# Dense stage of a two-layer graph network: how the inverse softmax denominators reach the partitions of the context

## The chip, the cores and the metric

One core of a Trainium2 chip runs the whole program. The metric is the time of one execution on the device, in microseconds (us). Lower is better. The five engines are PE (matrix products), DVE (vector), ACT (scalar functions), POOL and SP; here SP only issues transfers. Each engine takes its own instructions strictly in order, and they meet through semaphores.

## What is computed

Sixteen graphs of 512 nodes with 384 features pass through two layers. The first is a graph attention layer with 12 heads, the second a masked softmax attention with 6 heads of 64. The change lies in the second:

```python
q = _heads(seq_inputs @ Wq + bq)
k = _heads(seq_inputs @ Wk + bk)
v = _heads(seq_inputs @ Wv + bv)
scores = jnp.einsum('bhqd,bhkd->bhqk', q, k) / np.sqrt(HEAD_SIZE)
bias = jnp.where(graph_mask, 0.0, NEG)[:, None]
probs = jax.nn.softmax(scores + bias, axis=-1)
ctx = jnp.einsum('bhqk,bhkd->bhqd', probs, v)
ctx = ctx.transpose(0, 2, 1, 3).reshape(seq_inputs.shape[0], seq_inputs.shape[1], H)
return ctx @ Wf + bf
...
h = jnp.maximum(_layernorm(x, axis=-1), 0.0)
x = x + _L0_gnn_ref(h, adj, L0_gnn_W, L0_gnn_b, L0_gnn_w_src, L0_gnn_w_dst, L0_gnn_H_w, L0_gnn_H_b)
h = jnp.maximum(_layernorm(x, axis=-1), 0.0)
x = x + _L1_gnn_ref(h, L1_gnn_Wq, L1_gnn_bq, L1_gnn_Wk, L1_gnn_bk, L1_gnn_Wv, L1_gnn_bv, L1_gnn_Wf, L1_gnn_bf, adj)
```

## The kernel before

The program has two stages, one after the other. `graph_phase` does the first layer up to its raw sums and leaves four arrays per batch in DRAM (`gate`, `h0`, `raw`, `hmean`). `dense_phase`, which alone is changed, finishes the first layer from them and does the whole second layer. The dense stage takes the time from about 911 us to the end.

**Slots and entries.** The dense stage is a software pipeline written out by hand. A slot holds work of four batches: `att` (scores, exponentials, probabilities), `f` (layer norm, transposes and projections of the next batch), `tail` (what is left of the batch before) and `pre` (the end of the first layer, two batches ahead). `run_slots_ahead` (line 78) calls `slot(att, f, tail, pre)` 19 times on each engine: three slots ahead of a loop, six rounds of two slots inside a hardware loop (`Fori`), and four behind it. Thirteen slots have both a `tail` and a `pre` (pre = batch 3 to 15). A slot has E = 12 entries, `e` = 0 to 11; entry e computes the scores of head pair g = e // 4 and row tile t = e % 4. In entry e the engines also turn and multiply the probabilities of four and five entries ago (`turn_prob`, `attend`; the lag is 4 or 5), so the third head pair of a batch is finished in the entries 0 to 5 of the next slot, where that batch is `tail`.

**The piece that changes.** The softmax is not normalised before the product with v. `exponentials` (line 1202) leaves the row sums in `den`, one per query, with the queries on the partitions; the context `ps_o` has the 2 x 64 features of the pair on the partitions and the queries along the free axis. So the 8 inverse sums per partition (2 heads x 4 tiles) must be turned and copied to 64 partitions each. For head pair g the steps are, with the lag behind the last exponential in entries:

- `invert` (DVE, lag 0, lines 1474 to 1485): reciprocal, a high part as fp32r (`CAST`), and the low part by subtraction, into columns 0 to 1 and 32 to 33 of `rdn_parts`.
- `turn_rdn` (PE, lag 1, line 1345): four 128 x 128 transposes into the PSUM bank `ps_m`.
- `turned_rdn` (ACT, lag 1, line 1185): copy to `rdn_rows`.
- `spread_rdn` (PE, lag 2, line 1358): one product with the 0/1 matrix `select`, again into `ps_m`.
- `spread_rdn` (ACT, lag 2, line 1190): copy to `context`.
- `scale_context` (DVE, lag 4, line 1487): `ps_o` times `context`. `context_hi` (ACT) and `context_lo` (DVE) follow with lag 5.

Lag 0 of the pairs g = 0, 1 and 2 falls in entry 4, entry 8 and entry 0 of the next slot.

**SP's order.** In each slot SP issues `load_parts(pre)`, which is four transfers (`gate`, `h0`, `raw`, `hmean`: 768, 768, 794 and 192 KB, lines 1012 to 1015), the adjacency (line 1032), the residual (line 1040), then `x` after a step of DVE (line 1020), the store of x1 after a step of POOL (line 1026), and `store(tail)` once DVE has done the last residual in entry 11 (line 1046). ACT takes the loads in entry 1:

```python
def lone_share(b):
    act.wait_ge(raw_in.sem, raw_in.done(b, 16))
    act.wait_ge(hmean_in.sem, hmean_in.done(b, 16))
    act.wait_ge(x1_done.sem, x1_done.done(b, 0))
    for t in range(NT):
        act.activation(guest[:, t], hmean[:, :], ACT.Copy, scale=raw[:, t, D + GH:D + GH + 1]
                       ).then_inc(share_done.sem, 1)
```

It stands in ACT's queue behind the exponentials of entry 1 and ahead of everything of entry 2. `evacuate` of ACT and DVE frees the banks `ps_p` that `turn_prob` of PE fills, one entry later. `front_norm` (ACT, entry 2) and `elu` (DVE, entry 5: two operations on 1536 columns) are long steps in the same queues.

Of the kernel before, what the change touches and what calls it, by code (L numbers as in the profile page):

```python
# [29 lines left out]
P = 128  # L30
# [40 lines left out]
class Transfers:  # L71
# [6 lines left out]
    def sem(self, batch):  # L78
        return self.sems[batch.parity]
# [729 lines left out]
def dense_phase(nc, x, parts, b_g, x1, adj, w_q, b_q, w_k, b_k, w_v, b_v, w_f, b_f, out):  # L809
    with ExitStack() as ctx:  # L810
# [15 lines left out]
        select = sb("select", [P, P], F32R)  # L826
# [25 lines left out]
        rdn = sb("rdn", [P, NT, 2])  # L852
        rdn_parts = sb("rdn_parts", [P, NT, P])
        rdn_rows = sb("rdn_rows", [P, N], F32R)
# [8 lines left out]
        select32 = flat_prob[:, 4 * KT * D:4 * KT * D + P]  # L863
# [56 lines left out]
        rhi_done = steps("rhi_done", APAIRS)  # L920
        rlo_done = steps("rlo_done", APAIRS)
        rT_ready = steps("rT_ready", APAIRS)
        rT_done = steps("rT_done", APAIRS)
        spread_ready = steps("spread_ready", APAIRS)
        spread_done = steps("spread_done", APAIRS)
# [68 lines left out]
        def _(sp):  # L994
            for s in (raw_in, gate_in, h0_in, x_in, hmean_in, x1_out, adj_in, res_in, out_stored):
                sp.sem_inc(s.sem, s.credit)
# [51 lines left out]

            def slot(att, f, tail, pre):
                if pre is not None:  # L1050
                    load_parts(pre)
                if f is not None:
                    load(f)
                if tail is not None:
                    load_residual(tail)
                if pre is not None:
                    load_x(pre)
                    store_x1(pre)
                if tail is not None:
                    store(tail)  # L1060
# [5 lines left out]
        def _(pool):  # L1066
            for s in (rstd_done, mask_done, res_biased, gate_done, feat_done, x1_done):
                pool.sem_inc(s.sem, s.credit)
            pool.memset(ident[:, :], 0.0).then_inc(const_made, 1)
            pool.memset(select32, 0.0).then_inc(const_made, 1)  # L1070
            pool.memset(minus_half[:, :], -0.5).then_inc(const_made, 1)
            pool.wait_ge(const_made, 3)
# [3 lines left out]
            halves = select32.rearrange("p (a e) -> p a e", a=2)  # L1076
            pool.affine_select(out=halves, in_=halves, compare_op=ALU.not_equal, fill=1.0,
                               base=0, pattern=[[-1, 2], [0, AE]], channel_multiplier=1).then_inc(const_made, 1)
            pool.wait_ge(const_made, 5)
            pool.affine_select(out=halves, in_=halves, compare_op=ALU.not_equal, fill=1.0,  # L1080
                               base=-32, pattern=[[-1, 2], [0, AE]], channel_multiplier=1).then_inc(const_made, 1)
# [65 lines left out]
        def _(act):  # L1147
            for s in (h1_done, hi_done, qk_hi, v_done, exp_done, probT_act, rT_done, spread_done, chi_done,
                      share_done, ex_done):
                act.sem_inc(s.sem, s.credit)  # L1150
# [3 lines left out]
            act.wait_ge(const_made, 6)  # L1154
            act.activation(select[:, :], select32, ACT.Identity).then_inc(const_hi, 1)
            act.wait_ge(consts_in, 16 * 5)
            act.wait_ge(const_lo, 6)
# [26 lines left out]

            def turned_rdn(b, g):
                act.wait_ge(rT_ready.sem, rT_ready.done(b, g + 1))
                act.wait_ge(spread_ready.sem, spread_ready.done(b, g))
                act.activation(rdn_rows[:, :], ps_m[:, :], ACT.Copy).then_inc(rT_done.sem, 1)

            def spread_rdn(b, g):  # L1190
                act.wait_ge(spread_ready.sem, spread_ready.done(b, g + 1))
                act.wait_ge(chi_done.sem, chi_done.done(b, g))
                act.wait_ge(clo_done.sem, clo_done.done(b, g))
                act.activation(context[:, :], ps_m[:, :], ACT.Copy).then_inc(spread_done.sem, 1)
# [33 lines left out]
            def slot(att, f, tail, pre):  # L1228
                for e in range(E):
# [33 lines left out]
        def _(pe):  # L1263
            for s in (hT_ready, qk_ready, v_ready, score_ready, probT_ready, av_done, rT_ready,
                      spread_ready, f_ready):
                pe.sem_inc(s.sem, s.credit)
            pe.wait_ge(const_made, 6)
            pe.wait_ge(const_hi, 5)
            pe.wait_ge(const_lo, 6)
# [75 lines left out]
            def turn_rdn(b, g):  # L1345
                pe.wait_ge(rhi_done.sem, rhi_done.done(b, g + 1))
                pe.wait_ge(rlo_done.sem, rlo_done.done(b, g + 1))


                entry = (NT * (g + 1) + 1) % E  # L1350
                products = sum(at < entry for at in PROJECT_AT)
                pe.wait_ge(spread_done.sem, spread_done.done(b, g))
                pe.wait_ge(res_done.sem, res_done.done(b, products - NT if g < APAIRS - 1 else 0))
                for t in range(NT):
                    mm = pe.transpose(ps_m[:, t * P:(t + 1) * P], rdn_parts[:, t], ident[:, :])  # L1355
                mm.then_inc(rT_ready.sem, 1)

            def spread_rdn(b, g):
# [232 lines left out]
```

## Time and profile before

| | |
|---|---|
| median of 3 runs | 2221.9 us (2216.71 to 2222.37) |
| the profiled execution, its own time | 2206.24 us |
| its span in the trace | 2204.5 us |
| mean granted clock of PE | 0.944 of full speed |
| PE busy | 1891.2 us (86%) |
| DVE busy | 1387.8 us (63%) |
| ACT busy | 1079.6 us (49%) |
| POOL busy | 452.0 us (21%) |
| DRAM read and written | 141.73 MB and 63.76 MB |

Busy time counts an engine's instructions, not its waits. In the timelines below a row gives the start and the duration in us from the start of the span, the engine, the line of the kernel, the operation with its output and inputs, and in brackets how long the engine had been idle and what ended that. "SPq" is SP issuing a transfer; its duration is that of the issue, not of the transfer. The profiled execution was 16 us faster than the median of the others.

### The profile page before, as it was taken

To read this page: it belongs to the slowest core of one execution; us is meant where nothing else is said; L and a number is where in the kernel's file an instruction comes from. 1 tells how busy PE (TensorE), PEld (TensorE's weight loads), DVE (VectorE), ACT (ScalarE), POOL (GpSimd) and SP (SyncE) were. 2 spreads that over 40 slices of the span, in tenths; PEclk is the share of its full clock that TensorE was granted. 3 is DMA by queue.
4 is the path that set the end of the run, shared out by engine and by line. 5 is a ranking of instruction groups with operands and counts; after the bars stand their busy time and mean duration, and the time that the engine had idled before them with its cause. 6 is when DMAs were issued, how large, how long until landed. Compare 5 with 4: busy or idle time off the path is not lost.

```text
span 2204.5 us, 34482 instructions
## 1 busy us (share of the span) xinstructions
PE 1891.2 (86%) x9984; PEld 1181.3 (54%) x9984; DVE 1387.8 (63%) x2830; ACT 1079.6 (49%) x2441; POOL 452.0 (21%) x192
## 2 busy tenths in 40 slices
PE   3998989898989899306998898999989988998997
PEld 2555555555555555104665565656556655665665
DVE  3777777777777777516665555665565656565554
ACT  3444444444444444114645654565556455555553
POOL 0000000000000000055414332432343244314100
PEclk9999999999999999758999999999999999999999
DMA  3233333333333332232221221222032312221101
GB/s 113 106 121 121 120 120 120 120 125 119 133 118 131 120 126 103 82 128 95 82 77 63 97 96 42 98 88 104 30 110 83 101 38 97 95 79 61 34 29 44
DMA packets 96328, 207.58 MB, mean 94 GB/s; under 512 B 9538, under 2 KB 71380, under 8 KB 96148
## 3 DMA queue, kind: packets, MB, share of 16 engines
q1 hardware_dynamic: 96148, 205.52, 26.4%
q8 instruction: 72, 1.18, 0.2%
q14 instruction: 108, 0.88, 0.1%
HBM read 141.73 MB, written 63.76 MB: 93 GB/s over the span
## 4 chain that ended last, share of the span: by engine, by line
PE 35%; ACT 6%; DMA 6%; issue 5%; DVE 3%; SPq 2%; POOL 1%; ACTq 0%; DVEq 0%; POOLq 0%
PE a_ps_f L1277 10%; PE a_ps_p L1328 6%; PE a_ps_o L1341 6%; PE a_ps_m L1277 6%; PE a_ps_s L1317 5%; DMA a_hmean<-hmean_scratch 4%; ACT a_prob L1208 2%; DMA a_raw<-raw_scratch 2%; DVE a_raw L1508 1%; ACT a_h L1163 1%; PE a_ps_m L1355 1%; PE a_ps_f L1284 1%; ACT a_hT_hi L1170 1%; ACT a_guest L1221 1%; DVE a_prob L1464 1%
## 5 line engine op out<-in xcount | busy, mean ns | idle before, releaser
L773 DVE SCALAR_TENSOR_TENSOR g_prob<-g_g_all,g_qb,g_adjT 128x512 f32<-128x512 f32 x768 | 515.1, 742 | 89.5 <-PE g_ps_o L642 87.3
L642 PE MATMUL g_ps_o<-g_prob,g_h 128*33 128x512 f32 x1536 | 382.4, 618 | 38.9 <-DVE g_prob L773 38.9
L1464 DVE CUSTOM_DVE_ANT_0 a_prob<-a_ps_s,a_mask 128x512 f32<-128x512 f32 x384 | 249.3, 687 | 164.6 <-PE a_ps_s L1317 162.9
L1208 ACT ACTIVATE a_prob<-a_prob,a_neg_max 128x512 f32<-128x512 f32 x384 | 273.9, 716 | 60.6 <-DVE a_neg_max L1464 58.8
L1214 ACT ACTIVATE a_probT<-a_ps_p 128x512 f32<-128x512 f32 x192 | 114.3, 595 | 248.4 <-PE a_ps_p L1328 248.4
L642 PEld LDWEIGHTS g_ps_o<-g_prob,g_h 128*33 128x33 f32 x1536 | 93.3, 113 | 258.5 <-issue 159.2
L1328 PE MATMUL a_ps_p<-a_ident,a_prob 128*128 128x128 f32 x1536 | 211.3, 281 | 16.6 <-ACT a_prob L1208 16.0
L1328 PEld LDWEIGHTS a_ps_p<-a_ident,a_prob 128*128 128x128 f32 x1536 | 165.9, 141 | 88.0 <-issue 80.0
L1341 PE MATMUL a_ps_o<-a_probT,a_v 128*64 128x512 f32 x768 | 208.0, 620 | 0.0
L1451 DVE SCALAR_TENSOR_TENSOR a_s_lo<-a_ps_f,a_b_cols,a_s_hi 128x512 fp32r<-128x512 f32 x96 | 72.0, 750 | 214.9 <-ACT a_s_hi L1177 211.3
L382 POOL TENSOR_TENSOR g_rstd<-g_mv,g_minus_half 128x4 f32<-128x4 f32 x16 | 23.6, 1473 | 789.2 <-DVE g_mv L693 773.2
L1284 PE MATMUL a_ps_f<-a_ident,a_h 128*128 128x128 f32 x192 | 35.2, 328 | 159.3 <-ACT a_h L1163 79.5
L1472 DVE COPY a_probT<-a_ps_p 128x512 f32<-128x512 f32 x192 | 131.7, 686 | 15.3 <-PE a_ps_p L1328 15.1
L520 ACT ACTIVATE g_oT<-g_ps_o 128x512 f32<-128x512 f32 x96 | 57.6, 600 | 155.2 <-PE g_ps_o L642 155.2
L1177 ACT ACTIVATE a_s_hi<-a_ps_f,a_b_cols 128x512 fp32r<-128x512 f32 x96 | 66.4, 692 | 132.4 <-PE a_ps_f L1277 106.3
L1277 PE MATMUL a_ps_f<-a_hT_hi,a_w_hi 128*128 128x512 f32 x288 | 121.7, 423 | 1.6 <-ACT a_hT_hi L1170 1.6
L1126 POOL TENSOR_TENSOR a_rstd<-a_mv,a_minus_half 128x4 f32<-128x4 f32 x16 | 16.3, 1019 | 498.5 <-DVE a_mv L1432 498.5
L1284 PEld LDWEIGHTS a_ps_f<-a_ident,a_h 128*128 128x128 f32 x192 | 26.7, 167 | 164.9 <-issue 90.4
L1277 PE MATMUL a_ps_f<-a_hT_hi,a_w_lo 128*128 128x512 f32 x288 | 114.1, 396 | 0.0
L1277 PE MATMUL a_ps_f<-a_hT_lo,a_w_hi 128*128 128x512 f32 x288 | 113.7, 395 | 0.0
L1317 PE MATMUL a_ps_s<-a_s_hi 64*128 64x512 f32 x384 | 98.0, 507 | 3.7 <-DVE a_neg_max L1464 3.7
L416 ACT ACTIVATE g_h<-g_xin,g_shift,g_rstd 128x384 f32<-128x384 f32 x64 | 40.3, 702 | 112.5 <-DVE g_shift L699 112.5
(159 smaller groups left out, 3856.4 us busy)
## 6 DMA issues: line engine op xcount, KB each, us to landing
g_g_all<-g_rows_scratch SPq DMA_DIRECT2D x96, 512.0 KB, 5.5
raw_scratch<-g_raw SPq DMA_DIRECT2D x16, 794.0 KB, 4.6
a_raw<-raw_scratch SPq DMA_DIRECT2D x16, 794.0 KB, 8.5
g_xin<-x SPq DMA_DIRECT2D x16, 768.0 KB, 6.2
h_scratch<-g_h SPq DMA_DIRECT2D x16, 768.0 KB, 3.3
gate_scratch<-g_gate SPq DMA_DIRECT2D x16, 768.0 KB, 3.3
a_gate<-gate_scratch SPq DMA_DIRECT2D x16, 768.0 KB, 5.6
a_h<-h_scratch SPq DMA_DIRECT2D x16, 768.0 KB, 7.4
```

Of the source, the lines that this page charges most:

```text
L642: pe.matmul(ps_o[pr % 2][64 * a:64 * a + GE + 1, :], h2[att.parity][:, m, h], prob[:, n % 8], start=m == 0, stop=m == NT - 1).then_inc(pro ...
L773: dve.scalar_tensor_tensor(out=prob[:, n % 8], in0=g_all[:, g_slot(b, pr) + a], scalar=qb[p][:, m, h:h + 1], in1=adjT[p][:, m], op0=ALU.ma ...
L1208: act.activation(tile, tile, ACT.Exp, bias=neg_max[:, h, t:t + 1], scale=-1.0, accum_out=den[:, h, t:t + 1]).then_inc(exp_done.sem, 1)
L1214: act.activation(probT[:, 2 * (n % 2)], ps_p[0][:, :], ACT.Copy).then_inc(probT_act.sem, 1)
L1277: mm = pe.matmul(out, lhs, rhs, start=n == 0, stop=n == len(terms) - 1)
L1284: mm = pe.transpose(bank("hT", k)[:, t * P:(t + 1) * P], h1[:, t, k * P:(k + 1) * P], ident[:, :])
L1317: mm = pe.matmul(ps_s[a][:, :], q[rows, g, cols], k[rows, g, :], start=i == 0, stop=i == 2)
L1328: mm = pe.transpose(ps_p[a][:, t * P:(t + 1) * P], prob[:, prob_slot(b, g, t, a), m * P:(m + 1) * P], ident[:, :])
L1341: pe.matmul(ps_o[64 * a:64 * a + AE, :], v[b.parity][:, m, AE * h:AE * (h + 1)], probT[:, 2 * (n % 2) + a], start=m == 0, stop=m == NT - 1 ...
L1451: dve.scalar_tensor_tensor(out=s_lo[i][:, g], in0=bank("qk", n)[:, :], scalar=b_cols[:, i, g:g + 1], in1=s_hi[i][:, g], op0=ALU.add, op1=A ...
L1464: dve.tensor_tensor_reduce(out=prob[:, prob_slot(b, g, t, a)], in0=ps_s[a][:, :], in1=mask[b.parity][:, t], scale=-1.0 / AE ** 0.5, scalar ...
L1472: dve.tensor_copy(probT[:, 2 * (n % 2) + 1], ps_p[1][:, :]).then_inc(probT_dve.sem, 1)
```

## The change

In DVE's `invert` the reciprocals now fill 8 columns of a 128 x 32 tile `rdn` (the others stay zero), and one block transpose turns its four 32 x 32 blocks into `rdnT`: rows 32i to 32i + 7 of `rdnT` hold the 8 inverse rows for the partitions 32i to 32i + 31. SP writes these four pieces (8 rows of 128 B each) to a small DRAM array `rdn_rows` of 8 x 128 numbers per pair, waits until they are there, and loads each head's 512 numbers back to 64 partitions of `rdn_all`, 2 KB per partition, 256 KB in all. `scale_context` reads that tile. The four transposes and the product of PE, the two copies of ACT, the cast and the subtraction of DVE, and the constant `select` with its making are gone, and so are PE's waits for `ps_m` around them. The core of the diff:

```diff
@@ sync engine
+            def spread_rdn(b, g):
+                sp.wait_ge(turned_done.sem, turned_done.done(b, g + 1))
+                sp.sem_inc(alone_sp, 1)
+                for i in range(NT):
+                    sp.dma_start(rdn_rows[g, :, 32 * i:32 * (i + 1)], rdnT[32 * i:32 * i + 2 * NT, :]
+                                 ).then_inc(rdn_out.sem, 16)
+                sp.wait_ge(ctx_done.sem, ctx_done.done(b, (0, -1, 1)[g]))
+                sp.sem_inc(alone_sp, 1)
+                sp.wait_ge(rdn_out.sem, rdn_out.done(b, 64 * (g + 1)))
+                sp.sem_inc(alone_sp, 1)
+                sp.dma_start(rdn_all[g % 2][:, :],
+                             rdn_rows[g, :, :].rearrange("(a o t) n -> a o (t n)", a=2, o=1).broadcast_to([2, AE, N])
+                             ).then_inc(rdn_in[g].sem, 16)
+
             def slot(att, f, tail, pre):
+                if tail is not None:
+                    spread_rdn(tail, APAIRS - 1)
                 if pre is not None:
                     load_parts(pre)
                 if f is not None:
                     load(f)
                 if tail is not None:
                     load_residual(tail)
+                if att is not None:
+                    spread_rdn(att, 0)
                 if pre is not None:
                     load_x(pre)
+                if att is not None:
+                    spread_rdn(att, 1)
+                if pre is not None:
                     store_x1(pre)
                 if tail is not None:
                     store(tail)
@@ scalar engine
-                    for step, lag in ((turned_rdn, 1), (spread_rdn, 2)):
-                        pair = pair_at(att, tail, e, lag)
-                        if pair is not None:
-                            step(*pair)
@@ tensor engine
-                    for step, lag in ((turn_rdn, 1), (spread_rdn, 2)):
-                        pair = pair_at(att, tail, e, lag)
-                        if pair is not None:
-                            step(*pair)
@@ vector engine
-                dve.wait_ge(rlo_done.sem, rlo_done.done(b, g))
-                dve.reciprocal(rdn[:, :, :].rearrange("p t a -> p a t"), den[:, 2 * g:2 * g + 2]
+                dve.wait_ge(turned_done.sem, turned_done.done(b, g))
+                dve.reciprocal(rdn[:, 0:2 * NT].rearrange("p (a t) -> p a t", a=2), den[:, 2 * g:2 * g + 2]
                                ).then_inc(rdn_done.sem, 1)
                 dve.wait_ge(rdn_done.sem, rdn_done.done(b, g + 1))
-                dve.wait_ge(rT_ready.sem, rT_ready.done(b, g))
-                dve.tensor_copy(rdn_parts[:, :, 0:2].bitcast(F32R), rdn[:, :, :]).then_inc(rhi_done.sem, 1)
-                dve.wait_ge(rhi_done.sem, rhi_done.done(b, g + 1))
-                dve.tensor_tensor(rdn_parts[:, :, 32:34], rdn[:, :, :], rdn_parts[:, :, 0:2], ALU.subtract
-                                  ).then_inc(rlo_done.sem, 1)
+                dve.wait_ge(rdn_out.sem, rdn_out.done(b, 64 * g))
+                dve.transpose(rdnT[:, :], rdn[:, :]).then_inc(turned_done.sem, 1)
 
             def scale_context(b, g):
-                dve.wait_ge(spread_done.sem, spread_done.done(b, g + 1))
+                dve.wait_ge(rdn_in[g].sem, rdn_in[g].done(b, 16))
+                dve.wait_ge(chi_done.sem, chi_done.done(b, g))
+                dve.wait_ge(clo_done.sem, clo_done.done(b, g))
                 dve.wait_ge(av_done.sem, av_done.done(b, 8 * (g + 1)))
-                dve.tensor_tensor(context[:, :], ps_o[:, :], context[:, :], ALU.mult).then_inc(ctx_done.sem, 1)
+                dve.tensor_tensor(context[:, :], ps_o[:, :], rdn_all[g % 2][:, :], ALU.mult).then_inc(ctx_done.sem, 1)
```

SP's queue at the start of the first slot in the loop, before the change (`a_h` is the tile `h0`, loaded from `h_scratch`; the rows without a transfer compute addresses):

```order
L1012 ISA [waits a_x1_done]
L1012 DMA a_gate<-gate_scratch 128x1536
L1013 DMA a_h<-h_scratch 128x1536
L1014 ISA
L1014 DMA a_raw<-raw_scratch 128x1588
L1015 ISA
L1015 DMA a_hmean<-hmean_scratch 128x384
```

and with the change:

```order
L1049 DMA rdn_rows_scratch<-a_rdnT 8x32 [waits a_turned_done]
L1049 DMA rdn_rows_scratch<-a_rdnT 8x32 x3
L1051 REGISTER_ALU
L1053 ISA [waits a_ctx_done]
L1055 DMA a_rdn_all<-rdn_rows_scratch 128x1x512 [waits a_rdn_out]
L1006 REGISTER_ALU
L1008 ISA [waits a_x1_done]
L1008 DMA a_gate<-gate_scratch 128x1536
L1009 DMA a_h<-h_scratch 128x1536
L1010 ISA
L1010 DMA a_raw<-raw_scratch 128x1588
```

The four loads of `pre` now stand behind the writes, a wait for them and the load of `rdn_all`.

PE's queue in entry 1 of the same slot, between the product with v and the first part of the values, before the change:

```order
L1341 MATMUL a_ps_o<-a_probT,a_v 64x512 [waits a_probT_dve]
L1346 REGISTER_ALU
L1353 REGISTER_ALU [waits a_spread_done,a_rlo_done,a_rhi_done]
L1355 MATMUL a_ps_m<-a_ident,a_rdn_parts 128x128 [waits a_res_done]
L1355 MATMUL a_ps_m<-a_ident,a_rdn_parts 128x128 x3
L949 REGISTER_ALU
L1277 MATMUL a_ps_f<-a_w_hi,a_hT_hi 128x384 [waits a_qk_lo,a_qk_hi]
```

and with the change:

```order
L1333 MATMUL a_ps_o<-a_probT,a_v 64x512 [waits a_probT_dve]
L944 REGISTER_ALU
L1269 MATMUL a_ps_f<-a_w_hi,a_hT_hi 128x384 [waits a_qk_lo,a_qk_hi]
L1269 MATMUL a_ps_f<-a_w_lo,a_hT_hi 128x384
L1269 MATMUL a_ps_f<-a_w_hi,a_hT_lo 128x384
```

The four transposes are gone, and nothing took their place on PE.

## Rows read from the trace of the kernel before

**Rows 1.** The page, busy time and share of the span of one engine.
```profile
PE 1891.2 (86%) x9984; PEld 1181.3 (54%) x9984; DVE 1387.8 (63%) x2830; ACT 1079.6 (49%) x2441; POOL 452.0 (21%) x192
```
**Rows 2.** The chain of waits in order of time: start, us, what.
```profile
1453.34 9.14 DMA a_hmean<-hmean_scratch
```
**Rows 3.** Waits of the dense stage: us in total, times, longest.
```profile
ACT a_guest L1221 <- DMA a_hmean<-hmean_scratch: 47.1, 13, 24.5
```
**Rows 4.** Timeline of SP, start of one slot.
```profile
1450.37 0.40 SPq L1046 DMA_DIRECT2D out<-a_res  x1
1451.05 0.37 SPq L1012 DMA_DIRECT2D a_gate<-gate_scratch  x1
...
1453.34 0.50 SPq L1015 DMA_DIRECT2D a_hmean<-hmean_scratch  x1
```
**Rows 5.** Timeline of ACT in the same slot, entries 1 and 2.
```profile
1462.56 2.15 ACT L1221 ACTIVATE a_guest<-a_hmean,a_raw 128x384 f32<-128x384 f32 x4 [2.58 <-DMA a_hmean<-hmean_scratch]
...
1466.50 0.58 ACT L1194 ACTIVATE a_context<-a_ps_m 128x512 f32<-128x512 f32 x1
```
**Rows 6.** Timeline of PE in the same slot.
```profile
1457.19 0.66 PE L1355 MATMUL a_ps_m<-a_ident,a_rdn_parts 128*128 128x128 f32 x4
1457.61 0.42 PE L1277 MATMUL a_ps_f<-a_w_hi,a_hT_hi 128*128 128x384 f32 x1
...
1462.30 0.50 PE L1360 MATMUL a_ps_m<-a_rdn_rows,a_select 128*128 128x512 f32 x1
1462.64 0.34 PE L1277 MATMUL a_ps_f<-a_w_hi,a_hT_hi 128*128 128x384 f32 x1
...
1471.88 1.09 PE L1328 MATMUL a_ps_p<-a_ident,a_prob 128*128 128x128 f32 x8 [1.86 <-ACT a_prob L1208]
...
1490.86 1.09 PE L1284 MATMUL a_ps_f<-a_ident,a_h 128*128 128x128 f32 x4 [4.79 <-ACT a_hT_hi L1170]
```
**Rows 7.** Timeline of DVE in the same slot, entry 0.
```profile
1452.58 0.19 DVE L1478 RECIPROCAL a_rdn<-a_den 128x8 f32<-128x8 f32 x1
1452.80 0.17 DVE L1482 CAST a_rdn_parts<-a_rdn 128x8 fp32r<-128x8 f32 x1
```
**Rows 8.** Timeline of SP in the graph stage: small transfers, and a DRAM round trip.
```profile
4.70 0.90 SPq L284 DMA_DIRECT2D g_wsd<-g_w_dst  x2
...
45.96 0.32 SPq L324 DMA_DIRECT2D g_rows_scratch<-g_g_row  x1
47.63 2.89 SPq L332 DMA_DIRECT2D g_g_all<-g_rows_scratch  x4
```
**Rows 9.** Windows: engines' busy time, then granted clock, DMA share, GB/s.
```profile
1457.00:1458.00 1.00, 1.00 (x8) 0.81 (x7) 1.00 (x3) 1.00 (x4) 0.40 (x1) 1.00 1.02 411
...
930.00:932.00 2.00, 0.00 (x0) 0.00 (x0) 0.00 (x0) 0.00 (x0) 0.00 (x0) 0.50 0.06 11
```
**Rows 10.** Transfers from 890 to 945 us: KB, median us from issue to landing.
```profile
a_bias<-g_b SPq DMA_DIRECT2D x1, 192.0 KB, 24.4
```
**Rows 11.** Timelines of SP, DVE and ACT, start of a slot behind the loop's branch.
```profile
1525.23 0.40 SPq L1046 DMA_DIRECT2D out<-a_res  x1
...
1529.73 0.20 DVE L1478 RECIPROCAL a_rdn<-a_den 128x8 f32<-128x8 f32 x1
...
1538.13 2.14 ACT L1221 ACTIVATE a_guest<-a_hmean,a_raw 128x384 f32<-128x384 f32 x4 [1.15 <-DMA a_hmean<-hmean_scratch]
```
**Rows 12.** Windows: PE behind its idle time of 4.79 us.
```profile
1490.80:1495.20 4.40, 4.34 (x15) 3.94 (x17) 1.58 (x3) 0.60 (x1) 4.24 (x2) 0.50 0.01 4
```
**Rows 13.** Timelines of DVE and ACT in the slot with pre = batch 3.
```profile
1077.14 0.19 DVE L1478 RECIPROCAL a_rdn<-a_den 128x8 f32<-128x8 f32 x1
...
1083.99 2.13 ACT L1221 ACTIVATE a_guest<-a_hmean,a_raw 128x384 f32<-128x384 f32 x4
```
**Rows 14.** Timeline of DVE in the last slot.
```profile
2176.10 0.19 DVE L1478 RECIPROCAL a_rdn<-a_den 128x8 f32<-128x8 f32 x1
...
2184.28 0.69 DVE L1490 TENSOR_TENSOR a_context<-a_ps_o,a_context 128x512 f32<-128x512 f32 x1 [1.28 <-PE a_ps_o L1341]
```

More of the change, by code:

```diff
@@ L851, in dense_phase @@
         den = sb("den", [P, AH, NT])
-        rdn = sb("rdn", [P, NT, 2])
-        rdn_parts = sb("rdn_parts", [P, NT, P])
-        rdn_rows = sb("rdn_rows", [P, N], F32R)
+        rdn = sb("rdn", [P, 32])
+        rdnT = sb("rdnT", [P, 32])
+        rdn_all = [sb(f"rdn_all{i}", [P, N]) for i in range(2)]
         context = sb("context", [P, N])
@@ L919, in dense_phase @@
         rdn_done = steps("rdn_done", APAIRS)
[L920 to L925, printed above, removed]
+        turned_done = steps("turned_done", APAIRS)
+        rdn_out = Steps(sem("rdn_out"), 64 * APAIRS)
+        rdn_in = [Steps(sem(f"rdn_in{g}"), 16) for g in range(APAIRS)]
         ctx_done = steps("ctx_done", APAIRS)
@@ L994, in _ @@
         def _(sp):
-            for s in (raw_in, gate_in, h0_in, x_in, hmean_in, x1_out, adj_in, res_in, out_stored):
+            for s in (raw_in, gate_in, h0_in, x_in, hmean_in, x1_out, adj_in, res_in, out_stored,
+                      rdn_out, *rdn_in):
                 sp.sem_inc(s.sem, s.credit)
@@ L1069, in _ @@
             pool.memset(ident[:, :], 0.0).then_inc(const_made, 1)
[L1070 removed]
             pool.memset(minus_half[:, :], -0.5).then_inc(const_made, 1)
[L1072 removed]
+            pool.wait_ge(const_made, 2)
             pool.affine_select(out=ident[:, :], in_=ident[:, :], compare_op=ALU.not_equal, fill=1.0,
                                base=0, pattern=[[-1, P]], channel_multiplier=1).then_inc(const_made, 1)
[L1076 to L1081, printed above, removed]
+            pool.wait_ge(const_made, 3)
             pool.wait_ge(consts_in, 16 * 5)
@@ L1147, in _ @@
         def _(act):
-            for s in (h1_done, hi_done, qk_hi, v_done, exp_done, probT_act, rT_done, spread_done, chi_done,
+            for s in (h1_done, hi_done, qk_hi, v_done, exp_done, probT_act, chi_done,
                       share_done, ex_done):
@@ L1153, in _ @@
                 act.activation(w_hi[i][:, :, :], stage[i], ACT.Identity).then_inc(const_hi, 1)
-            act.wait_ge(const_made, 6)
-            act.activation(select[:, :], select32, ACT.Identity).then_inc(const_hi, 1)
             act.wait_ge(consts_in, 16 * 5)
-            act.wait_ge(const_lo, 6)
+            act.wait_ge(const_lo, 5)
             def front_norm(f):
@@ L1263, in _ @@
         def _(pe):
-            for s in (hT_ready, qk_ready, v_ready, score_ready, probT_ready, av_done, rT_ready,
-                      spread_ready, f_ready):
+            for s in (hT_ready, qk_ready, v_ready, score_ready, probT_ready, av_done, f_ready):
                 pe.sem_inc(s.sem, s.credit)
-            pe.wait_ge(const_made, 6)
-            pe.wait_ge(const_hi, 5)
-            pe.wait_ge(const_lo, 6)
+            pe.wait_ge(const_made, 3)
+            pe.wait_ge(const_hi, 4)
+            pe.wait_ge(const_lo, 5)
             def split_product(out, pairs):
@@ L1343, in attend, with project @@
                               ).then_inc(av_done.sem, 1)
[L1345 to L1358, printed above, removed]
-                pe.wait_ge(rT_done.sem, rT_done.done(b, g + 1))
-                pe.matmul(ps_m[:, :], select[:, :], rdn_rows[:, :], start=True, stop=True
-                          ).then_inc(spread_ready.sem, 1)
-            def project(att, b, t):
+            def project(b, t):
                 pe.wait_ge(chi_done.sem, chi_done.done(b, APAIRS))
@@ L1367, in project @@
                 pe.wait_ge(res_done.sem, res_done.done(b, t))
-                if att is not None:
-                    pe.wait_ge(spread_done.sem, spread_done.done(att, (PROJECT_AT[t] - 2) // NT))
-                else:
-                    pe.wait_ge(spread_done.sem, spread_done.done(b, APAIRS))
                 cols = slice(t * P, (t + 1) * P)
@@ L1400, in slot @@
                         for t in projected_at(e):
-                            project(att, tail, t)
+                            project(tail, t)
             run_slots_ahead(pe, slot)
```

23 lines of the change are left out of this document (6 added, 17 removed).

## The prediction

> **What bounds the kernel now.** I read the page first. PE is busy 86% of the span [rows 1], so PE time looks like what counts, and the change takes work from PE. The chain of waits corrects that. Through the dense stage it runs over PE, but once in each slot it leaves PE for a transfer: 9.14 us of the load of `hmean` [rows 2]. The table of waits says the same from ACT's side: in the dense stage `lone_share` waited 13 times for that load, 47.1 us in all, 24.5 of them once at the start [rows 3], so 12 slots of the steady part waited 1.9 us each. Then the timelines of one slot, which begins with SP's store of the batch before at 1450.37. SP issues the first load at 1451.05 and the one of `hmean` at 1453.34 [rows 4]; ACT idles 2.58 us, starts `lone_share` at 1462.56 and is then busy without a gap up to the exponentials of entry 3 [rows 5]. PE waits for those, idle 1.86 us, until 1471.88 [rows 6]. So in the first third of each slot the end is set by when SP gets to issue the loads, not by PE. A second idle time of 4.79 us in entry 6 [rows 6] comes from DVE's and ACT's queues, from `elu` on. Behind it PE sets the pace up to the next store.
>
> **The change part by part.** A slot stands for one of the 12 steady slots that have a load and a tail.
>
> PE loses a turn and a spread per head pair. From the start of the turn to the next operation pass 0.42 us, for the spread 0.34 [rows 6], three of each per slot, 2.3 us. Not all of it counts. The pair of entries 1 and 2 lies ahead of the wait for the loads, and the spread of entry 6 ahead of the 4.79 us: cover, worth nothing. The turns of entries 5 and 9 and the spread of entry 10 are on the path: 1.2 us.
>
> ACT loses two copies per pair, 0.58 us each [rows 5], some 0.5 in a full queue. Two lie on the path: the one of entry 2, between `lone_share` and the exponentials for which PE waits, and the one of entry 6, ahead of the copy that ends PE's 4.79 us. 1.0 us. The other four run beside PE's products.
>
> DVE gives up a cast and a subtraction (0.17 us the cast [rows 7]) for a block transpose of 32 columns, which the trace does not show. The bounds are 0.17 us, as the cast, and 0.69, as DVE's operation on 512 columns [rows 14]; I take 0.2, since 32 columns are nearer to 8 than to 512. DVE's new waits cost nothing: `scale_context` stands four of twelve entries behind the transposition, some 25 us of a slot of 75 [rows 4, 11], and the way over DRAM takes less than 15 (below).
>
> SP pays for all of it. The hand-over of the third pair now stands at the head of the slot, in front of `load_parts`. It waits for DVE's entry 0: the reciprocal starts at 1452.58 [rows 7], the turned tile is there at about 1453.0. Four small writes follow at a pitch of 0.45 us (two in 0.90 [rows 8]); the last starts at 1454.4. From the start of a small write to the load that waits for it pass 1.67 us in the graph stage [rows 8], so the load of `rdn_all` is issued at 1456.1 and the first load of `pre` at 1456.6, where it was 1451.05: 5.5 us later. Queued behind on SP are also the adjacency and the residual. POOL takes them behind its steps on `raw`, and those move as a whole with `raw`, so they add nothing.
>
> Then the transfer itself: 128 pieces of 2 KB, 0.26 MB. At a full share of the 16 DMA engines they move 411 GB/s [rows 9], 25.7 each, so evenly spread it takes 0.6 us. But its source is written as 2 rows repeated 64 times, while the loads that reach 411 GB/s have 128 rows outermost. The dearest neighbour is the bias load of 192 KB, whose source is also repeated inside: 24.4 us to landing [rows 10], with a mean DMA share of 0.06, one engine's worth [rows 9]. On one engine ours would take 10.2 us, on two 5.1. I take two, as the pattern has two rows, and keep 0.6 and 10.2 as the ends. The Trainium skill, page "DMA: Bandwidth & Descriptors", section "Rules for kernel authors", says that an outermost dimension of c < 16, such as a leading broadcast of c copies, confines a transfer to at most c engines. By that rule it is 5.1 us and the sum below; by an even spread, the second rival.
>
> On those two engines the loads queue behind it. `gate`, `h0`, `raw` and `hmean` are 2.58 MB, 0.16 MB per engine, 6.3 us. To 5.1 + 6.3 = 11.4 us comes what is no transfer: before, store and loads (3.37 MB, 8.2 us at 411 GB/s) took 12.2 us from 1450.37 to 1462.56, so at most 4.0, and I take 2, as a busy engine hides the gaps between issues. `hmean` lands at 1456.1 + 13.4 = 1469.5 instead of 1462.56: 6.9 us later. In 5 of the 12 slots, behind the loop's branch, the reciprocal comes 4.50 us behind the store instead of 2.21, and `hmean` 12.9 instead of 12.2 [rows 11]; there it is 8.5. The mean is 7.6 us. ACT was already waiting, so all of it reaches PE.
>
> PE then idles some 8 us in entry 3. Behind its 4.79 us the granted clock was 0.50, the level of 1.2 GHz, for 4.4 us [rows 12]. Half of 4.4 is 2.2 us of PE time, most of it beside ACT's chain; I take 0.8 and keep 0 and 2.2 as ends.
>
> The sum per slot: 7.6 + 0.8 - 1.2 - 1.0 = +6.2, times 12 = +74. In the slot with pre = batch 3 the loads used to be issued long before it. Now they follow its own reciprocal at 1077.14, so `hmean` lands 16.9 us behind that, at 1094.0 instead of before 1083.99 [rows 13]; less the savings and other waits there, +7. Three slots have no load behind a hand-over and only gain, two of them 2.3 us and the one that starts up 1.0: -5.6. In the last slot the turned tile is there at 2176.5 [rows 14], the rows are back at about 2186.2 (3.0 for the writes, 1.0 for issue and start, 5.1, and 0.6 to land), where the multiplication was ready at 2184.28 less PE's 0.8: +2.7. Total 74 + 7 - 5.6 + 2.7 = +78. The profiled execution took 2206.24 us, hence 2284; the median of the runs shown is 2221.9, 16 us above it, and on that I set the forecast, 2300.
>
> **The rivals.**
>
> *The way over DRAM is hidden.* This is the other side. Its place is SP's queue: if the loads come late without PE noticing, what is left is PE's 0.76 us, three times a slot, 16 slots: -36, 2186 us. For it: the consumer stands four entries behind, and PE is 86% busy. The skill (same page and section) advises to issue a transfer early and wait for it late, which the change does for `rdn_all`; by that rule it costs nothing. Against: ACT waited for `hmean` in every steady slot [rows 3], and the loads stand behind it. The point from which it decides: `hmean` no more than 2.2 us later, the saving on the path. The small writes alone take longer. Chance 0.04.
>
> *All 16 engines share the load of `rdn_all`.* (0.26 + 2.58) MB at 411 GB/s are 6.9 us, plus 2 to 4: `hmean` at 1465.0 to 1467.0, 2.5 to 4.5 us later, 4.2 on the mean with the slots behind the branch. With 0.6 for the clock and -2.2 that is +2.6, times 12 = +31, and +4, -5.6, 0: 2251 us, between 2236 and 2265. For it: every large transfer of the steady part reaches the full share. Against: none of those has 2 rows outermost. Chance 0.20.
>
> *One engine takes it.* Another 5.1 us in 13 slots and the last: 2371 us. For it: the bias load. Against: that one has other patterns, 128 x 12 x 32. Chance 0.04.
>
> *It cancels.* An even spread with little overhead and early hand-overs, within 7 us of 2221.9, 0.02. That the change does not do what it says I exclude: in the order of instructions PE's five per pair are gone and SP's five are there.
>
> **How the numbers follow.** Forecast 0.70 (its own range 2275 to 2330, from 0 to 2.2 us for the clock and the overhead of 1 to 4 us), even spread 0.20, one engine 0.04, hidden 0.04, cancelled 0.02. A measurement of this kernel can tell 0.3%, 7 us, from no change. Faster 0.04, same 0.02, slower 0.94. The range from 2240 to 2340 holds the forecast with its bounds and most of the second case.
>
> **What would show it.** In the changed profile: (1) PE without its turn and spread, some 36 us less busy; (2) the first load of `pre` issued 5 to 6 us behind the store, not 0.7, with a row of four small writes between; (3) the load of `rdn_all` landing in 6 to 8 us; 3 to 4 would be the even spread, over 11 one engine; (4) ACT's wait for `hmean` up from 1.9 to some 9 or 10 us in each slot, and PE idle about 8 us in entry 3 at a clock that then falls; (5) no wait of `scale_context` for its transfer, but in the last slot. The forecast is wrong if ACT's wait has not grown, if the period of a slot (about 75 us) is not some 6 us longer, or if DVE waits for `rdn_in` in the steady slots.

## The result, and the profile after

The change makes the kernel slower: 2299.3 us is the median of four runs (2297.24 to 2303.74), against 2221.0 (2216.71 to 2222.37) for four runs of the kernel before on the same chip (the three of the table above and one more). The quotient of the two medians is 1.035; the ratio on record, with which everything below is compared, is 1.037 with a 95% interval from 1.035 to 1.039. The profiled execution took 2303.74 us, span 2302.0.

The page, busy time and chain by engine and by line:

```profile
PE 1881.2 (82%) x9744; PEld 1164.4 (51%) x9744; DVE 1357.4 (59%) x2781; ACT 1031.1 (45%) x2344; POOL 451.0 (20%) x189
...
PE 32%; DMA 10%; issue 7%; DVE 3%; ACT 3%; SPq 2%; POOL 2%; DVEq 0%; ACTq 0%; POOLq 0%
PE a_ps_f L1269 10%; DMA a_hmean<-hmean_scratch 8%; PE a_ps_p L1320 6%; PE a_ps_o L1333 6%; PE a_ps_m L1269 5%; PE a_ps_s L1309 5%; DMA a_raw<-raw_scratch 2%; DVE a_raw L1472 1%; DMA rdn_rows_scratch<-a_rdnT 1%; PE a_ps_f L1276 1%; ACT a_hT_hi L1178 1%; ACT a_guest L1218 1%; DVE a_prob L1429 1%; SPq L1049 1%; ACT a_prob L1205 1%
```

Every engine has less to do than before and the span is longer. A load of 192 KB, `hmean`, makes up 8% of the chain, where it made up 4%. PE lost 240 instructions and only 10 us of busy time [rows 1]; more on that below.

Waits of the dense stage (us in total, times, longest):

```profile
ACT a_guest L1218 <- DMA a_hmean<-hmean_scratch: 206.8, 15, 27.5
...
PE a_ps_p L1320 <- ACT a_probT L1211: 127.0, 13, 10.1
```

The first line answers to [rows 3]. ACT's wait for `hmean` grew from 47.1 to 206.8 us. Without the one long wait at the start (24.5 and 27.5) it went from 22.6 to 179.3 us, in 12 and 14 waits. The second line is the same time as PE sees it: 13 idle times of about 10 us ahead of `turn_prob`. Before, PE's waits for that copy came to 0.6 us.

SP's timeline at the head of a slot (start, us, engine line op, out<-in), which answers to [rows 4]:

```profile
1490.01 0.40 SPq L1042 DMA_DIRECT2D out<-a_res  x1
1492.83 1.32 SPq L1049 DMA_DIRECT2D rdn_rows_scratch<-a_rdnT  x4
1495.82 0.53 SPq L1055 DMA_DIRECT2D a_rdn_all<-rdn_rows_scratch  x1
1496.63 0.36 SPq L1008 DMA_DIRECT2D a_gate<-gate_scratch  x1
...
1498.16 0.40 SPq L1011 DMA_DIRECT2D a_hmean<-hmean_scratch  x1
...
```

The load of `gate` is issued 6.6 us behind the store, where it was 0.7. Between them stand the hand-over's wait for DVE, the four small writes, the wait for those to land and the load of `rdn_all`. Then ACT and PE in the same slot:

```profile
1511.46 2.13 ACT L1218 ACTIVATE a_guest<-a_hmean,a_raw 128x384 f32<-128x384 f32 x4 [12.28 <-DMA a_hmean<-hmean_scratch]
```

```profile
1514.13 1.97 PE L1320 MATMUL a_ps_p<-a_ident,a_prob 128*128 128x128 f32 x8 [9.87 <-ACT a_probT L1211]
```

`lone_share` starts 21.45 us behind the store, where it was 12.19 [rows 4, 5]: 9.3 us later. In the next slot, behind the loop's branch, it is 22.5 (store 1571.82, ACT 1594.30), 9.6 us later than the 12.9 before. PE idles 9.87 us in entry 3; before, its idle time there was none, and 1.86 us in entry 4 [rows 6]. The stores of eight slots in a row, 1490.01 to 2151.68, stand 82.7 us apart; before, the same eight (1450.37 to 2050.51) stood 75.0 apart. So a slot grew by 7.7 us. The same timelines, on the mean of the 12 steady slots, with the kernel of the first experiment below beside them:

| us, mean of 12 slots | before | changed | `loads_first` |
|---|---|---|---|
| store to `lone_share` | 12.47 | 21.82 | 12.34 |
| `lone_share` to PE's turn in entry 4 | 9.33 | 9.45 | 8.81 |
| that turn to the next store | 53.29 | 51.52 | 51.56 |
| the slot | 75.09 | 82.78 | 72.71 |

Windows show which resource that is (engines' busy time, then granted clock, DMA share, GB/s). The first line is the microsecond behind the issue of `rdn_all`, the next three the beginning of the loads in this slot, the fifth their end; the last two are a load of `rdn_all` in the middle of the slot, where nothing else is under way:

```profile
1496.00:1497.00 1.00, 1.00 (x5) 0.19 (x3) 1.00 (x3) 1.00 (x3) 0.99 (x1) 1.00 0.00 0
1497.00:1498.00 1.00, 1.00 (x7) 1.00 (x8) 1.00 (x4) 1.00 (x4) 0.03 (x1) 1.00 0.65 72
1498.00:1499.00 1.00, 1.00 (x8) 0.71 (x8) 0.54 (x2) 0.46 (x3) 0.00 (x0) 1.00 0.70 104
1499.00:1500.00 1.00, 1.00 (x11) 0.64 (x8) 0.23 (x1) 0.18 (x1) 0.00 (x0) 1.00 0.81 215
...
1510.00:1511.00 1.00, 0.00 (x0) 0.00 (x0) 0.00 (x0) 0.00 (x0) 0.04 (x1) 0.50 0.15 51
...
1528.00:1529.00 1.00, 1.00 (x5) 0.82 (x6) 0.99 (x2) 1.00 (x4) 0.00 (x0) 1.00 0.13 43
1530.00:1531.00 1.00, 1.00 (x7) 0.48 (x6) 0.03 (x1) 0.69 (x1) 0.00 (x0) 1.00 0.13 51
```

A share of 0.13 is two engines of 16, and 51 GB/s is two times 25.7. So the pattern of 2 rows repeated 64 times is carried by two engines. That load in the middle of the slot was issued at 1525.66, and its last bytes move between 1532 and 1533, some 7 us later. At 1510 the rate is again 51 GB/s at a share of 0.15, and PE, ACT and DVE are idle. No view shows single DMA engines; read with the last two lines, the slot waits for two that still work off the loads queued behind `rdn_all`.

### The profile page after: what moved, and what is told of

Same layout as the page of the kernel before. It is cut to its first block, busy times and chain, and to the rows that moved or that the text cites. A ratio compares the mean times of both kernels' runs of the same rounds, so it can differ in the third digit from the quotient of the medians.

```text
span 2302.0 us, 34141 instructions
## 1 busy us (share of the span) xinstructions
PE 1881.2 (82%) x9744; PEld 1164.4 (51%) x9744; DVE 1357.4 (59%) x2781; ACT 1031.1 (45%) x2344; POOL 451.0 (20%) x189
## 4 chain that ended last, share of the span: by engine, by line
PE 32%; DMA 10%; issue 7%; DVE 3%; ACT 3%; SPq 2%; POOL 2%; DVEq 0%; ACTq 0%; POOLq 0%
PE a_ps_f L1269 10%; DMA a_hmean<-hmean_scratch 8%; PE a_ps_p L1320 6%; PE a_ps_o L1333 6%; PE a_ps_m L1269 5%; PE a_ps_s L1309 5%; DMA a_raw<-raw_scratch 2%; DVE a_raw L1472 1%; DMA rdn_rows_scratch<-a_rdnT 1%; PE a_ps_f L1276 1%; ACT a_hT_hi L1178 1%; ACT a_guest L1218 1%; DVE a_prob L1429 1%; SPq L1049 1%; ACT a_prob L1205 1%
## 5 line engine op out<-in xcount | busy, mean ns | idle before, releaser
L1320 PE MATMUL a_ps_p<-a_ident,a_prob 128*128 128x128 f32 x1536 | 222.3, 291 | 129.8 <-ACT a_probT L1211 127.0
L1320 PEld LDWEIGHTS a_ps_p<-a_ident,a_prob 128*128 128x128 f32 x1536 | 174.7, 147 | 202.9 <-ACT a_probT L1211 135.0
L1333 PE MATMUL a_ps_o<-a_probT,a_v 128*64 128x512 f32 x768 | 217.9, 647 | 0.2
L1218 ACT ACTIVATE a_guest<-a_hmean,a_raw 128x384 f32<-128x384 f32 x64 | 34.1, 603 | 206.8 <-DMA a_hmean<-hmean_scratch 206.8
## 6 DMA issues: line engine op xcount, KB each, us to landing
a_raw<-raw_scratch SPq DMA_DIRECT2D x16, 794.0 KB, 12.7
```

Of the source, the lines that this page charges most:

```text
L1320: mm = pe.transpose(ps_p[a][:, t * P:(t + 1) * P], prob[:, prob_slot(b, g, t, a), m * P:(m + 1) * P], ident[:, :])
L1333: pe.matmul(ps_o[64 * a:64 * a + AE, :], v[b.parity][:, m, AE * h:AE * (h + 1)], probT[:, 2 * (n % 2) + a], start=m == 0, stop=m == NT - 1 ...
```

## The experiments

All ratios are to the kernel before, run on the same chip, whose median was 2211 to 2221 us there; "+29 us" is what such a ratio has above 1, times 2221. Since the chips differ by up to 10 us, an expected time is compared by its distance from the 2221 on which the expectations were set, not as it stands.

**loads_first.** Is it the place at the head of SP's queue, or the way over DRAM as such? The hand-over of the third pair moves behind the loads.

```diff
             def slot(att, f, tail, pre):
-                if tail is not None:
-                    spread_rdn(tail, APAIRS - 1)
                 if pre is not None:
...
                     load_residual(tail)
+                if tail is not None:
+                    spread_rdn(tail, APAIRS - 1)
```

> The changed kernel, with SP's hand-over of the third head pair moved behind the loads of pre, the adjacency and the residual, nothing else. Theory (the cost is the place of the hand-over in SP's queue, ahead of the loads): hmean lands where it did before the change, ACT waits for it 2 to 3 us per slot, and what is left is the work taken from PE and ACT, 2.2 us in each of 16 slots, less 3 us in the last: 2185 to 2200 us. Rival 1 (the extra traffic through DRAM costs, wherever it stands): 2270 us or more. Rival 2 (the wait of scale_context for its transfer): DVE waits for rdn_all in every slot, and the time stays near 2299.

Measured: 2179.0 us, ratio 0.986 (0.981 to 0.990), 32 us below the kernel before, where 21 to 36 were expected. SP's timeline, and ACT in that slot:

```profile
1438.44 0.40 SPq L1042 DMA_DIRECT2D out<-a_res  x1
1439.10 0.37 SPq L1008 DMA_DIRECT2D a_gate<-gate_scratch  x1
...
1443.59 4.76 SPq L1049 DMA_DIRECT2D rdn_rows_scratch<-a_rdnT  x4
1454.88 0.55 SPq L1055 DMA_DIRECT2D a_rdn_all<-rdn_rows_scratch  x1
```

```profile
1450.64 2.14 ACT L1218 ACTIVATE a_guest<-a_hmean,a_raw 128x384 f32<-128x384 f32 x4 [3.03 <-DMA a_hmean<-hmean_scratch]
```

`lone_share` starts 12.2 us behind the store again, as before the change. The writes now stand behind 3.6 MB of loads, and the load of `rdn_all` is issued 16.4 us behind the store instead of 5.8, with the same two rows outermost. In the steady slots that costs next to nothing (DVE waits for it 1.5 us in all); in the last slot DVE waits 9.0 us for it, against 5.0 in the changed kernel. The other changes are all still in. So one position in SP's queue is worth the difference of the two ratios, 0.051 or 114 us, and the rest of the change is worth -32 us. By the table above `lone_share` comes 9.5 us later in the changed kernel than here, which in 12 slots makes 114. Between the two profiled executions it is more, 126 us (2303.74 and 2177.93).

**even_spread.** The load of `rdn_all` in two transfers of 64 rows each, one per head, in the change's order.

```diff
-                sp.dma_start(rdn_all[g % 2][:, :],
-                             rdn_rows[g, :, :].rearrange("(a o t) n -> a o (t n)", a=2, o=1).broadcast_to([2, AE, N])
-                             ).then_inc(rdn_in[g].sem, 16)
+                for a in range(2):
+                    sp.dma_start(rdn_all[g % 2][AE * a:AE * (a + 1), :],
+                                 rdn_rows[g, NT * a:NT * (a + 1), :].rearrange("(o t) n -> o (t n)", o=1).broadcast_to([AE, N])
+                                 ).then_inc(rdn_in[g].sem, 16)
...
```

What is left out counts 32 on the semaphore `rdn_in` instead of 16.

> The changed kernel in its order, with the load of rdn_all written as two transfers of 64 rows each, one per head, so that the outermost dimension of each is 64 and not 2. Theory (on two engines the load takes 5.1 us, and the loads of pre queue behind it there): each new transfer runs at the full DMA share, hmean lands 4 to 4.5 us earlier in 13 slots, less 0.5 for the second issue: 2240 to 2255 us. Rival (the wait alone costs, the engines do not matter): 2295 to 2305.

Measured: 2259.2 us, ratio 1.021 (1.017 to 1.025), +46 us, where 19 to 34 were expected: `lone_share` came 3.4 us earlier than in the changed kernel on the mean of the 12 slots, not 4 to 4.5. Its trace has the two halves landing in 2.9 us (page section on DMA issues):

```profile
a_rdn_all<-rdn_rows_scratch SPq DMA_DIRECT2D x96, 128.0 KB, 2.9
```

With the same bytes on 64 rows outermost, `hmean` lands 8.9 us behind its issue instead of 12.7. The concentration on two engines costs 1.037 - 1.021, 36 us. The rest of the delay, the hand-over ahead of the loads, remains.

**both.** The two edits together.

> Both edits together: loads first, and the load of rdn_all on 64 rows per transfer. Theory: like loads_first, 3 to 5 us less by the last slot and by the residual that no longer queues: 2183 to 2197 us. Rival 1 (traffic): 2260 or more.

Measured: 2176.8 us, 0.983 (0.979 to 0.988), 37 us below the kernel before, as expected (24 to 38), and the same as `loads_first` within the intervals. Behind the loads no difference between the two ways of writing the load can be told in the total; in the last slot DVE waits 5.6 us for it instead of 9.0.

**before_wait.** The cost of the wait for DVE alone. The kernel before, with SP waiting at the head of the slot for the last of DVE's steps of the inversion, and nothing else.

```diff
             def slot(att, f, tail, pre):
+                if tail is not None:
+                    sp.wait_ge(rlo_done.sem, rlo_done.done(tail, APAIRS))
+                    sp.sem_inc(alone_sp, 1)
```

> The kernel before the change, with one wait of SP more: ahead of the loads of pre it waits for DVE's last step on the denominators of the third pair (entry 0). No transfer is added. Theory: the loads are issued 2.2 us later in 7 steady slots and 3.9 us later in 5, and some 5 us in the slot that starts the loop, and PE idles as much longer: +40 us, 2250 to 2270 us. Rival (the loads have slack, or the cost lies in the new transfers): 2219 to 2228.

Measured: 2239.7 us, 1.013 (1.009 to 1.017), +29 us, the lower end of what the theory expected (+40, from 29 to 49) and far above its rival (at most +7). The first load is issued 3.4 us later on the mean of the 12 slots, but `lone_share` starts only 2.5 us later, which in 12 slots makes the 29. `hmean` landed in 8.7 us from its issue instead of 9.2; that the store of `out` had drained by then would explain it and was not tried. ACT's wait grew from 47.1 to 76.2 us:

```profile
ACT a_guest L1224 <- DMA a_hmean<-hmean_scratch: 76.2, 14, 24.5
```

**round_trip.** The same wait, and then four small writes and the wait for their landing, without the load of `rdn_all`.

```diff
...
+                    for i in range(NT):
+                        sp.dma_start(g_rows[0, 0:8, 32 * i:32 * (i + 1)], ident[32 * i:32 * i + 8, 0:32]
+                                     ).then_inc(ghost_out.sem, 16)
+                    sp.wait_ge(ghost_out.sem, ghost_out.done(tail, 64))
+                    sp.sem_inc(alone_sp, 1)
```

> The kernel before the change with, ahead of the loads of pre, the wait for DVE's entry 0, four small writes (8 x 32 numbers each, from a constant tile) and the wait until they have landed; no load of rdn_all, and PE, ACT and DVE as before. It separates the round trip from the load behind it. Theory: to the 28 us of the wait alone come 3.0 us per slot for issues and landing in 13 slots, 39 us: 2272 to 2290 us. Rival (the writes overlap with the store of out and cost little): 2240 to 2255.

Measured: 2280.3 us, 1.032 (1.029 to 1.035), +71 us, just above the upper end expected (51 to 69). Beyond the wait for DVE, four writes of 1 KB and the wait for them cost 42 us, 3.2 in each of 13 slots. The timeline has them at 2.6 us from the first write to the next issue:

```profile
1564.23 1.32 SPq L1055 DMA_DIRECT2D g_rows_scratch<-a_ident  x4
1566.79 0.37 SPq L1013 DMA_DIRECT2D a_gate<-gate_scratch  x1
```

**ghost_two and ghost_even.** The transfer alone, without wait or writes: the kernel before loads 208 KB that nobody reads ahead of the other loads, as 2 rows repeated 64 times or as two transfers of 64 rows.

```diff
+            def ghost_load(b):
...
+                sp.dma_start(ghost[:, :],
+                             g_rows[0, 0:2, 0:416].rearrange("a (o n) -> a o n", o=1).broadcast_to([2, AE, 416])
+                             ).then_inc(ghost_in.sem, 16)
...
             def slot(att, f, tail, pre):
+                if tail is not None:
+                    ghost_load(tail)
```

> The kernel before the change, with one transfer more at the head of each slot with a tail, ahead of the loads of pre and without any wait for data: 2 rows of DRAM repeated 64 times each into an unused tile of 128 x 416 numbers (0.21 MB). It measures the disputed transfer by itself. Theory: it runs on 2 of 16 engines (DMA share 0.13), 106 KB each at 25.5 GB/s, 4.2 us, and holds back the loads by about as much and 0.5 for the issue: +50 us, 2260 to 2280 us. Rival (spread over all): 2225 to 2235.

> The same bytes as in ghost_two, at the same place, as two transfers with 64 rows outermost. Theory: full DMA share, 0.5 us of transfer and 1 us of issues in 12 slots: +10 to +18 us, 2231 to 2239 us. Rival (the bytes cost, not the number of engines): as ghost_two.

Measured: two engines 2250.6 us, 1.015 (1.012 to 1.018), +32 us; evenly spread 2226.3, 1.0035 (1.002 to 1.005), +8 us. Both are below what was expected (39 to 59, and 10 to 18), and their difference is the point: 24 us for 208 KB on two engines is 30 us for the 256 KB of `rdn_all`, beside the 36 of `even_spread`. In `ghost_two` the load of `hmean` takes 12.6 us to land, as in the changed kernel, and in `ghost_even` 9.4:

```profile
a_hmean<-hmean_scratch SPq DMA_DIRECT2D x16, 192.0 KB, 12.6
```

```profile
a_hmean<-hmean_scratch SPq DMA_DIRECT2D x16, 192.0 KB, 9.4
```

**after_share3.** Would it help to let ACT do `lone_share` later? The changed kernel with `SHARE_AT = 3` instead of 1.

> The changed kernel in its own order, with one number changed: ACT takes hmean in entry 3 instead of entry 1. Theory (the late loads cost because ACT, strictly in order, stands in front of them): hmean lands as late as in the changed kernel, some 21 us behind the store, but ACT gets there later and PE's idle time of 10 us in entry 3 goes; POOL's third step then ends some 4 us later than ACT's exponential of entry 4 wants it, so part stays: 2225 to 2260 us. Rival (the DMA engines or SP set the slot's length themselves): 2290 or more.

Measured: 2245.9 us, 1.016 (1.014 to 1.018), +35 us, inside what was expected (4 to 39). `hmean` lands as late behind its issue as in the changed kernel (13.0 us, 12.7 there), yet 47 us are back, so it was this wait of ACT, at this place of its queue, that carried the delay to PE. It is no cure:

```profile
ACT a_guest L1223 <- POOL a_raw L1107: 69.7, 16, 6.6
...
ACT a_guest L1218 <- DMA a_hmean<-hmean_scratch: 64.4, 14, 26.4
```

The wait for the load falls from 206.8 to 64.4 us, but the next operation on the same data waits 69.7 for POOL, 10.8 before.

**share2, share3 and before_share2.** `both` with `SHARE_AT` at 2 or 3, and the kernel before with 2, which shows whose gain it is.

```diff
-        SHARE_AT = 1
+        SHARE_AT = 2
```

> Both edits, and ACT's lone_share moved from entry 1 to entry 2, so that ACT meets the loads some 5 us later. Theory: the rest of ACT's wait for hmean (1 to 3 us per slot) goes, and with it 0.5 to 1.9 us of PE's idle time in entry 4; POOL's third step still finds its input: 2165 to 2185 us. Rival (ACT or POOL takes the place of the wait): no faster than both.

> Both edits, loads first and 64 rows outermost, with ACT's lone_share in entry 3 instead of 2 or 1. Theory: ACT's wait for hmean was already gone with entry 2, so nothing more is won, and POOL may wait for ACT: 2168 to 2182 us.

> The kernel before the change with ACT's lone_share in entry 2 instead of entry 1, nothing of the change. It tells how much of the fastest version is owed to the change. Theory: ACT's wait for hmean (1.9 us per slot) goes and PE's idle time in entry 4 (0.2 to 1.9 us, some 1 us on the mean) with it: 8 to 20 us less than the kernel before. Rival (that wait was covered by others): within 4 us of it.

Measured: `share2` 2173.9 us, 0.980 (0.977 to 0.983); `share3` 2167.1, 0.981 (0.979 to 0.983); `before_share2` 2219.6, 1.002 (1.000 to 1.004). By their ratios `share2`, `share3` and `both` (0.983) can't be told apart; `share3` ran on a chip on which the kernel before was faster too. In `share2` ACT's wait for `hmean` is gone but for the first, and what is won by it over `both` is within the intervals. Moving the step alone does nothing for the kernel before: it had been expected to gain 8 to 20 us, and that is refuted. Of the 2% by which `share2` and `share3` lie below the kernel before, `loads_first` has 1.4 and `both` 1.7, so most comes from the change itself, with its loads first.

## Why the prediction was right, and where it was not

**The mechanism** was the one forecast: SP's queue, not PE, pays. `loads_first` parts the measured +82 in two: with the hand-over behind the loads the change gains 32 us, and its place ahead of them costs 114. The pieces of the 114, each measured by itself, add up: the wait for DVE 29, the writes and their landing 42, the two engines 36, the issue and bytes of an evenly spread load 8 (`ghost_even`), together 115. The first two and the last were measured in the kernel before, beside PE's turns and spreads; that they cost the same in the changed kernel is assumed. By the intervals of the ratios a piece is known to within 4 to 11 us, so that the sum comes within 1 us is partly luck.

**The work taken away.** Forecast were 36 us of PE time and 2.2 us per slot on the path. By the table of the 12 slots, 0.5 us went between `lone_share` and PE's turn in entry 4 (9.33 to 8.81, in `loads_first`) and 1.8 from there to the store (53.29 to 51.52), together 2.3. The slot of `loads_first` is 2.4 us shorter than before, in 12 slots 29 us, where the ratio says 32. No run parts PE's share of it from ACT's. Of the page's PE time, though, only 10 us are gone instead of 36. In `loads_first`, where PE does the same work, it reads 1860.7 us, 30 below [rows 1]. The 20 between that and 1881.2 fit the products that ran at the lower clock behind the idle time: PE was busy 3.87 us at 0.50 in the slot shown below, half of it lost, which in 12 slots makes 23 (an estimate from that one slot). So the sign (1) that the prediction gave for its first step was misleading: busy time depends on the clock, and only `loads_first` shows the saving.

**DVE.** The transpose was forecast at 0.2 us and took 0.212 on the mean of 48:

```profile
L1447 DVE STREAM_TRANSPOSE a_rdnT<-a_rdn 128x32 f32<-128x32 f32 x48 | 10.2, 212 | 4.9
L1454 DVE TENSOR_TENSOR a_context<-a_ps_o,a_rdn_all 128x512 f32<-128x512 f32 x48 | 33.2, 691 | 6.4 <-DMA a_rdn_all<-rdn_rows_scratch 5.0
```

The second line is `scale_context`. Of its 48 executions one waited noticeably for its transfer, 5.0 us in the last slot, as forecast: there 11.1 us passed from the reciprocal (2271.50) to the multiplication (2282.64), 3.0 more than before [rows 14], forecast 2.7. By the Trainium skill, page "DMA: Bandwidth & Descriptors", section "Rules for kernel authors", a transfer is issued early and waited for late; for `rdn_all` the change does that, and this row agrees that, but for the last slot, it is hidden. The cost falls on the loads behind it.

**SP.** The first load was forecast 6.2 us behind the store and came 6.6 behind, with the load of `rdn_all` at 5.8 (forecast 5.7). The wait of ACT was forecast at 9 or 10 us per slot and was 12.28 in the slot shown.

**Two engines** were taken for `rdn_all` on the count of rows alone, against an even spread at 0.20. The windows show the share of 0.13 at 51 GB/s, and 7 us from issue to the last bytes, inside the 6 to 8 forecast. The same page and section of the Trainium skill says that an outermost dimension of c below 16 keeps a transfer on at most c engines; the trace agrees for c = 2, by the share and by the 36 us that `even_spread` gets back.

**The step that missed** is the size of the delay of `hmean` behind that transfer. From the issue of `rdn_all` to `lone_share` 13.4 us were forecast: 5.1 for `rdn_all` on its two engines, 6.3 for their part of the loads, and 2 "as a busy engine hides the gaps between issues", with 4.0 as the upper bound. It took 15.3 on the mean of the 12 slots (15.6 in the one shown, 1495.82 to 1511.46), so that last term is 3.9 us, nearly twice what was chosen and at the bound. `lone_share` came 9.35 us later on the mean instead of 7.6. Part of the term is seen in the windows: no bytes move before 1497, 1.2 us behind the issue, and the next 3 us move 391 KB, which take 1.0 us at the 411 GB/s of [rows 9]. It is not peculiar to the two engines: in `even_spread`, whose load and the loads behind it are 6.9 us by their bytes, 12.0 us passed from the first issue of `rdn_all` to `lone_share`, 5.1 beyond the bytes, some 0.5 of them for the second issue. So what failed is the choice of 2 below a bound of 4.0, on the assumption that a busy engine hides the gaps: nearly the whole bound was there. What makes up the rest of the term stays open.

**The clock** was forecast to cost 0.8 us of the path per slot. PE did run at 0.50 of full speed for some 5 us behind its idle time (windows, columns as above):

```profile
1508.00:1513.00 5.00, 0.00 (x0) 0.00 (x0) 0.00 (x0) 1.54 (x4) 2.04 (x1) 0.50 0.45 159
1513.00:1518.00 5.00, 3.87 (x13) 1.94 (x13) 0.69 (x1) 5.00 (x12) 4.76 (x3) 0.50 0.01 5
1518.00:1523.00 5.00, 5.00 (x29) 3.33 (x29) 2.02 (x6) 4.19 (x11) 5.00 (x3) 0.99 0.00 0
```

ACT has its own work all through that stretch, so most of this lies beside it. From `lone_share` to PE's turn in entry 4 pass 9.45 us on the mean of the 12 slots (8.81 to 10.28), and 8.81 in `loads_first`, where PE does not idle so long before and runs at the full clock. The 0.6 us between them is what the lower clock can have cost the path, against 0.8 forecast.

**The sum.** Per slot: 9.35 later, 0.1 for the next stretch (0.6 for the clock less 0.5 saved), 1.8 saved behind it is 7.7, and the period says 7.7; forecast were 7.6 + 0.8 - 2.2 = 6.2. Twelve periods make 92 us. At the first store of the dense stage the changed kernel is 8.9 us behind, of which 3.1 are there before its first load of that stage (917.48 and 920.54) and so are not owed to the change; behind the twelve slots 3.7 come back. Together that is 97.5, the difference of the two profiled executions. The forecast had 78. That the median nevertheless came out at 2299.3 where 2300 was predicted is luck: the forecast set its sum on the median of the runs, 16 us above the profile from which the terms were read, while the profile of the changed kernel lies 4 above its own median, and these 20 us cancel the miss of 19.5 in the sum. By the medians the change costs 78 us, by the profiles 97; the shares of a slot given here are those of the profiles.

**The rivals** are out: hidden, 2186 us, fails at its own condition, `hmean` no more than 2.2 us later. The even spread was forecast at 2251, between 2236 and 2265. It got its trial in `even_spread`, whose ratio of 1.021 would be 2267 here: 2 above its range, as its sum held the same 2 to 4 us for the gaps. One engine would show a share of 0.06, and it is 0.13. Cancelled, 2221.9, is far outside what was measured.

## What to carry to other kernels

Before a step goes onto a queue that issues transfers, look at what stands behind it there: here a wait for data, four small writes, the wait for them and a transfer on two engines, put ahead of independent loads, cost 114 us, and behind the loads that cost was gone and the work taken from PE and ACT showed as a gain of 32. Look at the outermost dimension of a broadcast: with 64 rows there instead of 2, 36 of the 114 us came back. Where it stands behind the loads, no difference was left in the total. Where a saving on the busiest engine is to be checked, do not read its busy time alone when idle times have changed; the clock changes with them.

## What the runs showed of the hardware that was not expected

- A row of loads takes longer than its bytes explain: from the issue of `rdn_all` to `lone_share` 15.3 us for what adds up to 11.4 on two engines, and 12.0 for 6.9 with that load evenly spread. In the windows of the changed kernel 1.2 us pass before anything moves, and then come 3 us at a share of 0.65 to 0.81 that move only 72 to 215 GB/s.
- Small writes behind 3.6 MB of loads: in `loads_first` the four issues took 4.76 us instead of 1.32, and the wait for their landing reached 7.6 us (1.7 at most in the changed kernel):

```profile
SPq L1054 <- DMA rdn_rows_scratch<-a_rdnT: 105.1, 48, 7.6
```

- Waiting cost less than its length: in `before_wait` the loads were issued 3.4 us later on the mean and `lone_share` started 2.5 us later. `hmean` landed 0.5 us sooner from its issue, 8.7 instead of 9.2.
